# Per-pixel 3x3 filter: blend strips of 16 rows in 16x8 blocks by channel halves, instead of strips of 8 rows in 8x16 blocks

## The diff under test

A strip has 16 rows, and a block is 16 rows x 8 columns of input, which gives 18 x 6 output pixels (108 columns of the matmul in place of 140). A row of the image takes 43 blocks, in eleven groups of four (the last of three). A unit of work is one strip for one half of the channels; its data fill the same `x_rows` slot as a strip did before, in rows of 4 KB for each partition and channel (2 KB before). The masked band of the strip is made once and kept in 13 buffers, so that the second half uses it again. `out_rows` holds one channel half of 18 rows, and is carried from the unit two before. The blend is unrolled in the program, without hardware loops. GpSimd refines in three column chunks instead of two, with up to four of its steps in a unit in place of three in a strip. The diff is cut; left out are the waits of the queues at the seams between stages.

```diff
@@ -52,45 +52,47 @@
 PAIR_TAPS = (K + 1) * JK
 
 
-ZC = 14
+ZC = 6
 IC = ZC + 2
 BLOCKS_W = -(-W // ZC)
-GROUP = 3
+GROUP = 4
 GROUPS = -(-BLOCKS_W // GROUP)
 GROUP_COLS = GROUP * ZC
-LAST_COLS = W - (GROUPS - 1) * GROUP_COLS
-SR = TILE_ROWS
+SR = 2 * TILE_ROWS
 OR = SR + 2
 STRIPS = H // SR
+HALVES = STRIPS * CH
+STRIP_STEPS = CH * GROUPS
+STEPS = STRIPS * STRIP_STEPS
 KW_PITCH = W
+KW_TAIL = 8
 PARTS = 3
 KW_PLANES = PARTS * KK
 KW_SPLIT = ((0, 16), (16, KW_PLANES))
 PAD = 16
-XW = PAD + CH * SR * W + PAD
+XW = PAD + CH * TILE_ROWS * W + PAD
 QUARTERS = 4
 Q = P // QUARTERS
 QROWS = SR // QUARTERS
+GS = P // Q
 OUT_BANKS = 4
 OUT_BUFS = 3
 RING = 4
-KW_BUFS = 4
-KW_AHEAD = KW_BUFS - 1
-LOOP_STRIPS = SLOTS * OUT_BUFS
-STORES_OF = [len(range(b, STRIPS, OUT_BUFS)) for b in range(OUT_BUFS)]
-IMAGE_GROUPS = STRIPS * GROUPS
-HALF_GROUPS = 3
-CARRIES = 2 * (STRIPS - 1)
+BANDS = 13
+SPREAD_LEAD = 10
+KW_BUFS = 2
+HALF_GROUPS = 6
 STORE_PARTS = 2
-
-
-CHUNK_COLS = [9 * ZC, W - 9 * ZC]
+CARRIES = 2 * (HALVES - CH)
+
+
+CHUNK_COLS = [14 * ZC, 14 * ZC, W - 28 * ZC]
 CHUNK = max(CHUNK_COLS)
 CHUNKS = (H // P) * len(CHUNK_COLS)
 WHOLE_ROWS = P // K * K
 COEF_ROWS = [slice(a, WHOLE_ROWS, K) for a in range(K)] + [slice(a, a + 1, 1) for a in range(WHOLE_ROWS, P)]
 COEF_STORES = [sum(1 + (0 < (ht * P + rows.start) % K) for rows in COEF_ROWS) for ht in range(H // P)]
-assert STRIPS == TILES and STRIPS % SLOTS == 0 and QROWS * IC == Q and 0 < LAST_COLS <= ZC
+assert HALVES % SLOTS == 0 and QROWS * IC == Q and ZC % K == 0 and STRIPS % KW_BUFS == 0
 assert GROUP * OR * ZC <= 512 and SLOTS_OF_SUMS * JK <= 512
 
 
@@ -143,11 +145,11 @@
     x_rows = [sb(f"x_rows{q}", [P, XW]) for q in range(SLOTS)]
     tiles = [t[:, PAD:XW - PAD].rearrange("p (c h w) -> p c h w", c=CH, h=TILE_ROWS) for t in x_rows]
     strips_in = [t[:, PAD:XW - PAD].rearrange("p (g o) -> p g o", o=QROWS * W) for t in x_rows]
-    kw = [sb(f"kw_strip{b}", [P, OR, KW_PITCH], bf16) for b in range(KW_BUFS)]
-    shared = sb("shared", [P, RING * GROUP * C])
-    turned = [shared[:, r * GROUP * C:(r + 1) * GROUP * C].rearrange("p (b c) -> p b c", c=C) for r in range(RING)]
-    band = [sb(f"band{t}", [P, GROUP, OR, ZC]) for t in range(RING)]
-    out_rows = [sb(f"out_rows{b}", [P, CH, OR, W]) for b in range(OUT_BUFS)]
+    kw = [sb(f"kw_strip{b}", [P, OR * KW_PITCH + KW_TAIL], bf16) for b in range(KW_BUFS)]
+    shared = sb("shared", [P, max(RING * GROUP * P, 4 * W + WH * UNIT_ROWS * JK)])
+    turned = [shared[:, r * GROUP * P:(r + 1) * GROUP * P].rearrange("p (b c) -> p b c", c=P) for r in range(RING)]
+    band = [sb(f"band{t}", [P, GROUP, OR, ZC]) for t in range(BANDS)]
+    out_rows = [sb(f"out_rows{b}", [P, OR, W]) for b in range(OUT_BUFS)]
     const_sb = sb("const_sb", [P, const.shape[1]])
     spread_sb = sb("spread_sb", [P, K, P], bf16)
...
@@ -230,25 +232,42 @@
     carried = sem("carried")
     stored = [sem(f"stored{b}") for b in range(OUT_BUFS)]
 
-    def group(img, s, t=0):
-
-        return img * IMAGE_GROUPS + s * GROUPS + t
-
     def coef_stores(chunks):
 
         return sum(COEF_STORES[n % CHUNKS // len(CHUNK_COLS)] for n in range(chunks))
 
+    def blocks_of(t):
+        return min(GROUP, BLOCKS_W - t * GROUP)
+
     def cols_of(t):
-        return GROUP_COLS if t < GROUPS - 1 else LAST_COLS
-
-    def blocks_of(t):
-        return [ZC] * GROUP if t < GROUPS - 1 else [LAST_COLS]
+        return min(GROUP_COLS, W - t * GROUP_COLS)
+
+    def step_of(img, u, t=0):
+
+        return img * STEPS + u * GROUPS + t
+
+    def band_of(img, n, t=0):
+
+        return (img * STRIPS + n) * GROUPS + t
+
+    def last_step_of(band):
+
+        strip, t = divmod(band, GROUPS)
+        return (strip * CH + CH - 1) * GROUPS + t
+
+    def spread_at(x, follows, leads):
+
+        if x < SPREAD_LEAD and not follows:
+            return (0, x + 2) if x + 2 < GROUPS else None
+        n, k = divmod(x + STRIP_STEPS - SPREAD_LEAD, STRIP_STEPS)
+        return (n, k // 2) if k % 2 == 0 and (n < STRIPS or leads) else None
+
+    def carries(u, part):
+
+        img, u = divmod(u, HALVES)
+        return img * CARRIES + 2 * (u - CH) + part + 1
 
     GATHERS_BEFORE = 2
-    SPREADS_BEFORE = 2
-    BLENDS_BEFORE = 2 * RING
...
@@ -266,55 +285,30 @@
             if stage == "scan":
                 scan(img, before, after)
             else:
-                blend(img, after, before[1] if before[0] == "scan" else None)
+                blend(img, before, after)
 
     def blends_before_scan(img):
 
         return sum(stage == "blend" for stage, _ in order[:order.index(("scan", img))])
 
-    def every_strip(eng, strip):
-
-        for j in range(SLOTS):
-            strip(0, j)
-        with eng.Fori(0, (STRIPS - 2 * SLOTS) // LOOP_STRIPS) as m:
-            for j in range(SLOTS, SLOTS + LOOP_STRIPS):
-                strip(m, j)
-        m, j0 = divmod(STRIPS - SLOTS, LOOP_STRIPS)
-        for j in range(j0, j0 + SLOTS):
-            strip(m, j)
-
-    def strip_of(m, j):
-
-        return m * LOOP_STRIPS + j
-
-    def is_first(m, j):
-        return isinstance(m, int) and strip_of(m, j) == 0
-
-    def is_last(m, j):
-        return isinstance(m, int) and strip_of(m, j) == STRIPS - 1
-
-    def in_last(m):
-        return isinstance(m, int) and m > 0
-
-    def in_first(m):
-        return isinstance(m, int) and m == 0
-
-    def store_rows(queue, img, m, j, part):
-
-        lo = SR // 2 if part else 1 if is_first(m, j) else 0
-        hi = SR // 2 if not part else SR + 1 if is_last(m, j) else SR
-        at = img * (C * H * W) + m * (LOOP_STRIPS * SR * W) + (j * SR - 1 + lo) * W
-        dst = bass.AP(out.tensor, at, [[H * W, P], [P * H * W, CH], [1, (hi - lo) * W]])
-        queue.dma_start(dst, out_rows[j % OUT_BUFS][:, :, lo:hi, :].rearrange("p c y w -> p c (y w)"))\
-            .then_inc(stored[j % OUT_BUFS], 16)
-
-    def load_quarters(queue, img, m, j, quarters):
-
+    def store_rows(queue, img, u, part):
+
+        n, c = divmod(u, CH)
+        lo = SR // 2 if part else 1 if n == 0 else 0
+        hi = SR // 2 if not part else SR + 1 if n == STRIPS - 1 else SR
+        buf = (img * HALVES + u) % OUT_BUFS
+        dst = bass.AP(out.tensor, (img * C + c * P) * (H * W) + (n * SR - 1 + lo) * W,
+                      [[H * W, P], [1, (hi - lo) * W]])
+        queue.dma_start(dst, out_rows[buf][:, lo:hi, :].rearrange("p y w -> p (y w)")).then_inc(stored[buf], 16)
+
+    def load_quarters(queue, img, u, quarters):
+
...
@@ -329,22 +323,18 @@
 
             load_tile(img, 0, q)
 
-        def load_kw(img, m, j):
-
-            src = coefs[bass.ds(img, 1)].rearrange("n p h w -> p (n h) w")
-            lo = 1 if is_first(m, j) else 0
-            hi = OR - 1 if is_last(m, j) else OR
-            for a, b in KW_SPLIT:
-                nc.sync.dma_start(kw[j % KW_BUFS][a:b, lo:hi, :],
-                                  src[a:b, bass.ds(m * (LOOP_STRIPS * SR) + (j * SR - 1 + lo), hi - lo), :])\
-                    .then_inc(kw_in[j % KW_BUFS], 16)
-
-        def first_kw(img, j):
-
-            if j == 0:
+        def load_kw(img, n):
+
+            if n == 0:
                 sp.wait_ge(coefs_stored, 16 * coef_stores(CHUNKS * (img + 1)))
                 sp.wait_ge(cleared, 1)
-            load_kw(img, 0, j)
+            src = coefs[bass.ds(img, 1)].rearrange("n p h w -> p (n h w)")
+            lo = 1 if n == 0 else 0
+            hi = OR - 1 if n == STRIPS - 1 else OR
+            at = n * SR - 1
+            for a, b in KW_SPLIT:
+                nc.sync.dma_start(kw[n % KW_BUFS][a:b, lo * W:hi * W], src[a:b, (at + lo) * W:(at + hi) * W])\
+                    .then_inc(kw_in[n % KW_BUFS], 16)
 
         def scan(img, before, after):
...
-
-            def strip(m, j):
-                s = strip_of(m, j)
-                if not in_last(m) or j % SLOTS + KW_AHEAD < SLOTS:
-                    if not is_first(m, j):
-                        sp.wait_ge(spreaded, group(img, s))
-                    load_kw(img, m, j + KW_AHEAD)
-                elif after[0] == "blend":
-                    sp.wait_ge(spreaded, group(img, s))
-                    first_kw(after[1], (j + KW_AHEAD) % SLOTS)
-                if not in_last(m):
-                    sp.wait_ge(collected, COLLECTS_BEFORE + 2 * group(img, s + 1))
-                    load_quarters(nc.sync, img, m, j + SLOTS, range(QUARTERS // 2))
+                    load_quarters(nc.sync, after[1], q, range(QUARTERS // 2))
+
+        def blend(img, before, after):
+
+            for u in range(HALVES):
+                n, c = divmod(u, CH)
+                if c == 0 and (n + KW_BUFS < STRIPS or after[0] == "blend"):
+                    sp.wait_ge(spreaded, band_of(img, n + 1))
+                    load_kw(*((img, n + KW_BUFS) if n + KW_BUFS < STRIPS else (after[1], n + KW_BUFS - STRIPS)))
+                if u + SLOTS < HALVES or after[0] == "blend":
+                    sp.wait_ge(collected, step_of(img, u + 1))
```

(300 more changed lines are left out.)

42 lines of the change are left out of this document (17 added, 25 removed).

## The program it belongs to

```python
def _L0_conv_ref(x, w_comp, w_gen, b_gen):
    K = 3
    B, C, H, W = x.shape            # 4, 256, 256, 256, float32
    KK = K * K
    compressed = jnp.einsum('bchw,oc->bohw', x, w_comp)          # 64 channels
    logits = lax.conv_general_dilated(compressed, w_gen, window_strides=(1, 1), padding='SAME',
                 dimension_numbers=('NCHW', 'OIHW', 'NCHW')) + b_gen[None, :, None, None]
    kw = jax.nn.softmax(logits, axis=1)
    kw = kw.reshape(B, H, W, K, K) * _hamming2d()
    kw = kw / (kw.sum(axis=(-1, -2), keepdims=True) + 1e-08)
    kw = jnp.transpose(kw, (0, 3, 4, 1, 2)).reshape(B, KK, H, W)
    xp = jnp.pad(x, ((0, 0), (0, 0), (1, 1), (1, 1)), mode='reflect')
    agg = jnp.zeros_like(x)
    for i in range(K):
        for j in range(K):
            agg = agg + xp[:, :, i:i + H, j:j + W] * kw[:, i * K + j][:, None]
    return x + (x - agg)
```

## Baseline

| what | value |
|---|---|
| time, median of 3 runs | 2339.7 us (2334.26 to 2346.26) |
| profiled execution: its time, and its span | 2339.57 us, 2337.8 us |
| busy: TensorE matmul, weight load, VectorE, ScalarE, GpSimd | 93%, 74%, 63%, 42%, 61% |
| moved by DMA | 859.26 MB, mean 368 GB/s |
| blend matmuls (L515), records | 9728, busy 1327.7 us |
| turning of x (L767), VectorE | 896, busy 794.6 us |
| band masks (L754), 128x420 | 768, busy 439.2 us |
| collecting copies (L618), ScalarE | 1792, busy 790.6 us |
| carries (L944), GpSimd | 248, busy 318.5 us, 1284 ns each |
| longest idle of TensorE between 2155 and 2190 us | 6.2 us, ended by "issue" |

### Profiler output for the unedited kernel

How to read it: one execution, slowest core, us unless ns; L and a number is a source line. 1 busy time by engine, 2 the same in 40 slices (tenths; PEclk the granted TensorE clock), 3 DMA queues, 4 the chain that set the end, 5 groups by cost and what they waited for, 6 DMA issues and landing times. The chain is left out here.

```text
span 2337.8 us, 47211 instructions
## 1 busy us (share of the span) xinstructions
PE 2172.8 (93%) x15040; PEld 1740.4 (74%) x15040; DVE 1479.3 (63%) x2651; ACT 986.2 (42%) x2145; POOL 1414.4 (61%) x1368
## 2 busy tenths in 40 slices
PE   8999999999899899999989889888889998998998
PEld 3555555555598899945569889788788897998997
DVE  1333434444687788723467777676767786887886
ACT  1222222222255555612235445445445564565565
POOL 1000499969879873439608994871989994343333
PEclk9999999999899999999999989999999999999999
DMA  9999999999899999999989999999999999999998
GB/s 388 353 343 352 363 362 364 375 344 367 271 362 377 394 358 412 415 423 376 354 269 361 373 399 321 316 371 354 353 358 409 383 397 382 376 412 403 375 412 324
DMA packets 273419, 859.26 MB, mean 368 GB/s; under 512 B 25520, under 2 KB 35360, under 8 KB 240448
## 3 DMA queue, kind: packets, MB, share of 16 engines
q1 hardware_dynamic: 114112, 420.88, 48.5%
q0 software_dynamic: 78720, 292.09, 32.1%
q10 hardware_dynamic: 80384, 143.68, 18.0%
HBM read 564.49 MB, written 292.03 MB: 366 GB/s over the span
## 5 line engine op out<-in xcount | busy, mean ns | idle before, releaser
L515 PE MATMUL bank<-band,shared 128*128 128x140 f32 x9728 | 1327.7, 288 | 101.5 <-ACT out_rows L618 94.3
L515 PEld LDWEIGHTS bank<-band,shared 128*128 128x128 f32 x9728 | 1300.4, 195 | 137.5 <-ACT out_rows L618 78.8
L618 ACT COPY out_rows<-bank 128x420 f32<-128x420 f32 (+1 forms) x1792 | 790.6, 468 | 710.8 <-PE bank L515 442.7
L767 DVE STREAM_TRANSPOSE shared<-x_rows 128x768 f32<-128x768 f32 (+1 forms) x896 | 794.6, 887 | 0.2 <-issue 0.2
L754 DVE TENSOR_TENSOR band<-bank,const_sb 128x420 f32<-128x420 f32 x768 | 439.2, 572 | 318.7 <-PE bank L500 293.6
L411 PE MATMUL bank<-x_rows,comp_sb 128*64 128x512 f32 x2048 | 497.9, 607 | 13.3 <-DMA x_rows<-x 12.9
L308 POOL DMA_DIRECT2D out<-out_rows x256 | 191.3, 747 | 368.5 <-ACT out_rows L618 314.3
L944 POOL TENSOR_TENSOR out_rows<-out_rows 128x504 f32<-128x504 f32 x248 | 318.5, 1284 | 148.8 <-ACT out_rows L618 141.8
L573 ACT COPY shared<-bank 128x512 f32<-128x512 f32 x256 | 149.7, 585 | 595.2 <-PE bank L411 580.1
L875 POOL TENSOR_TENSOR norm<-norm,const_sb 128x16 f32<-128x16 f32 (+3 forms) x128 | 372.9, 2913 | 7.0
L425 PEld LDWEIGHTS bank<-gen_sb,shared 128*128 128x128 f32 x2048 | 250.2, 191 | 163.3 <-issue 144.4
...
...
## 6 DMA issues: line engine op xcount, KB each, us to landing
x_rows<-x SPq DMA_DIRECT2D x256, 1024.0 KB, 7.9
out<-out_rows POOLq DMA_DIRECT2D x248, 1024.0 KB, 13.7
x_rows<-x SPq DMA_DIRECT2D x256, 512.0 KB, 13.5
x_rows<-x ACTq DMA_DIRECT2D x256, 512.0 KB, 11.2
...
```

The source lines that it names most:

```text
L515: last = nc.tensor.matmul(o[:, :, b * ZC:b * ZC + cols], turned[r][:, b, c * P:(c + 1) * P], band[r][:, b, :, 0:cols], start=True, stop=Tr ...
L618: nc.scalar.copy(out_rows[buf][:, c, :, t * GROUP_COLS:t * GROUP_COLS + cols], blend_ps[(2 * (j * GROUPS + t) + c) % OUT_BANKS][:, 0:OR * ...
L767: nc.vector.transpose(turned[(j * GROUPS + t) % RING][:, 0:n].rearrange("p b c -> p (b c)"), bass.AP(x_rows[j % SLOTS], PAD + t * GROUP_CO ...
```

## Timing with the edit

Run time went up by 1.7%.

The kernel after takes 2378.85 us (median of 4, 2373.29 to 2383.71) beside 2337.95 us before (median of four runs, the three of the table above and one more): a ratio of 1.0169 (95% interval 1.0133 to 1.0205), 41 us slower, where 2280 us were forecast.

What follows compares the result with a forecast made beforehand. With TensorE relieved, DMA was to bind the blend at about 10.1 us a half-strip. Saving 13 us there and 48 at loop edges, 2340 less 61 gave 2279 us; predicted 2280, range 2225 to 2350.

Steps and rivals of the forecast that it cites:

- GpSimd's carries halve, which is off the path.: GpSimd in the blend: carries halve, off the path, so no time was counted for them.
- smaller pieces for DMA: DMA in the blend: bytes stay, loads come in 4 KB pieces, but coefficient stores break into narrower pieces; no size given.
- About 97 ns for a record of 108 columns.: TensorE in the blend: a 108-column record takes about 97 ns, between 90 ns at 40 columns and 119 at 140.
- 9.3 us forecast: TensorE in the blend: 86 records and half of eleven spreads need 9.3 us a half-strip; the old strip about 10.2.
- VectorE, forecast at 9.3 us a half-strip: VectorE in the blend: by its slope it needs a similar 9.3 us a half-strip.
- Two loop edges in each blend, 48 us.: Blend's hardware loops: some 6 us lost at each edge, about two edges in each of four blends; unrolling saves 48 us.
- forecast of 61 us less: Whole kernel: 2340 less 61 is 2279 us, from the shorter undisturbed period and the loop edges.
- 13 less forecast: Undisturbed blend period: falls from 10.2 to about 10.1 us with DMA binding; 128 times 0.1 is 13 us.
- The other side named by the forecast: TensorE in the blend: records at 121 ns make a half-strip 11.4 us, total about 2490 us; slower had chance 0.18.

Runs made afterwards that it cites:

- the longer strip: Kernel before with the narrow block's matmuls done three times instead of once for each channel half, eight more records a strip: 2368.36 us, ratio 1.0141.

## Review

### Why the prediction was wrong

The main cause of the loss is on GpSimd: the change cuts its refinement of the coefficients into three column chunks instead of two, and so its work ahead of blend 0 ends too late. With two chunks put back, and all else of the change left, the kernel took 2344.7 us instead of 2378.9 (ratio to the kernel before 1.0029 instead of 1.0169). That is 34 of the 41 us. With three chunks kept and only the work ahead of blend 0 shortened by one of them it took 2349.3 us, which is 29.5 of the 34.

**"GpSimd's carries halve, which is off the path."** This is the step that failed: the forecast put GpSimd's part at nothing. The carries did halve (318.5 to 176.9 us), and GpSimd was less busy over the whole kernel (1414.4 to 1310.1 us). But a chunk has a price that does not shrink with its width. Two chunks more over the same columns made the refinement of image 0 last 268.6 us instead of 243.8, some 12 us for each; 5.7 us of that is the issue of a chunk's eight stores. The work ahead of blend 0 (an image and a half, three chunks more) ended at 669.9 us instead of 634.9, while blend 0 began at 627 us after and 628 us before. ScalarE, which had filled its three output buffers by 666 us, stood still for 29.9 us until GpSimd had sent stores and added the carry, and TensorE for 27.0 us. TensorE's granted clock, 1.00 from 640 us until it stopped, fell to 0.50 while it stood still. The forecast read the narrower chunks only as smaller pieces for DMA. It asked how busy GpSimd is and not when it has to be free.

**A second reason for the same stall** was not tried by itself. Between the end of the work ahead (669.9 us) and the first stores of the blend (680.3 us) the change has GpSimd begin the next chunk, where it waited 8.5 us for raw data; the kernel before sends its first stores before any such step. In the kernel with a chunk less ahead the same two steps stand there, with a wait of 13.9 us, and cost little, because GpSimd was free from 626 us on. So they lengthen the stall only when GpSimd is already late. By how much is not shown.

**The extra chunk makes this stall with the old blocks as well.** Put on the kernel before, without any new block but with one more refinement step in each strip, three chunks cost 84 us (2421.5 us), and ScalarE stood still for 21.2 us at the same place. That it costs 84 us there and 34 us with the new blocks was not foreseen by any theory, and how much of the 84 us belongs to the extra step is not separated. With the longer strip and the written-out loops added to it, the old blend still took 2404.2 us, 25 us more than the change. The new blocks thus bear a loaded GpSimd better. Its carries, 142 us shorter in all, are the likely reason; loads in 4 KB rows (174,058 DMA packets for 273,419) are another one, and no run parts them.

**"About 97 ns for a record of 108 columns."** Wrong in size, and with it the sign: 112 ns. Where nothing disturbs it, a half-strip takes TensorE 10.51 or 10.80 us in turn, 10.65 on average, against 10.19 us for the old strip and 9.3 us forecast. The error was to take 90 ns from a group of four 40-column records as the floor; in that group the second record starts 36 ns after the first, and the others 103 to 112 ns apart. Records of 40 columns in a row of twelve start 112 ns apart, just as those of 108 do, and records of 36 and of 72 columns are alike too (213 ns at half the clock); those of 140 take 119 ns. So with 128x128 fp32 weights a record cost 112 ns at 40 and at 108 columns, and blocks of fewer columns did not make it cheaper. The Trainium skill, "TensorE: Matmul & The Clock Gate", section "LDWEIGHTS (loading the stationary operand)", puts a weight load at its columns divided by 1.2, in ns, whatever the rows; for 128 columns that is an estimate of 107 ns. By that rule, which would have set the floor, the trace agrees within 5 ns at a granted clock of 1.00, and not at 0.50, where a record took 213 ns. VectorE, forecast at 9.3 us a half-strip, was busy some 9.7 us of it (an estimate from 90 busy us of 100 in blend 3), still less than TensorE.

**What the longer half-strip cost** is much less than 128 x 0.46 = 59 us. On the old blend, 0.90 us more in each strip, 115 us in all, raised the time by 31 us: nothing in blends 1 and 2, which took 384 to 396 us with a strip of 10.2 or of 11.1 us, and 17 us in blend 3. Scaled, the change would pay about 16 us for its records, an estimate. The two kernels that have the loops written out and two chunks are 20 us apart (2344.7 us with the new blocks and 2325.0 with the old), but not in the same places: in their profiled executions blend 3 has 5 of the 19 us, blend 1 has 6, and 5 lie behind the last matmul. So that the two figures are near each other does not show that the records are the cause.

**"Two loop edges in each blend, 48 us."** Wrong in count and in price. The loop has two rounds of twelve strips, so one jump back in a blend, and in all four blends of the kernel before the strip there takes 14.5 to 18.3 us instead of 10.2. With the loops written out and nothing else the kernel before took 2325.0 us, 12 us less. The hole at the edge was real (32.5 busy us of 40 became 38.2), but in blend 3 DMA was at a share of 1.04 with the loop and without it, and the strips around it gave all of it back (346.3 us against 344.4). In the profiled executions 11.7 us of the gain lie in blend 1; that they come from its edge is not shown.

**The sum** as the runs leave it: the third chunk 34 us, the rest of the change about 20, the written-out loops 13 less. That these give the 41 us is no check, since each is the difference of one kernel to the next on the way from after to before. It does show where the forecast of 61 us less went wrong by 102: 34 on GpSimd, put at nothing; 33 on the half-strip, 13 less forecast and 20 more measured; 35 on the loop edges. What of the 20 us is records, DMA rows, the last stores or the lighter carries, and what alone sets blends 1 and 2 at 385 us, was not isolated.

**The other side named by the forecast**, 121 ns a record and 2490 us, had the right engine and the right direction for the blocks, but charged every microsecond of the strip to the time. It was not what made the kernel slower. Its rows held the right price already: eight records took 1.04 us in the scan and take 1.04 us in the blend after, where sixteen take 1.93, and (1.93 - 1.04) / 8 is 0.111 us. The rest of the 1.04 us is the run-out of the last record, counted once for a row and not for each record.
